# Attention scores and values in two groups a pair of heads instead of five, in a one-core attention and expert kernel

**Trace summary.** One profiled execution on the slowest core, in us unless ns is written; L12 is line 12 of the kernel. 1 busy time (PEld: TensorE's weight loads), 2 busy tenths in 40 slices (PEclk: granted clock), 3 DMA queues, 4 the chain that ended last, 5 costly groups with the idle time before them and its releaser, 6 DMA issues.

```text
span 1056.9 us, 23328 instructions
## 1 busy us (share of the span) xinstructions
PE 994.3 (94%) x8871; PEld 684.2 (65%) x8871; DVE 874.1 (83%) x1730; ACT 670.4 (63%) x1077; POOL 606.8 (57%) x593
## 2 busy tenths in 40 slices
PE   4999989999998999999999999999999999999884
PEld 2675565666665767676767676767676676767563
DVE  5678748898989998988998879898888899889972
ACT  1342445766666677777677868676878766776551
POOL 0311538888897565565756374756475666557421
PEclk9999999999999999999999999999999999999896
DMA  9301214443433353543544353545253335445530
GB/s 259 95 2 46 55 52 110 109 98 96 104 101 97 99 147 83 134 98 83 123 123 119 98 136 83 121 107 139 71 129 89 88 98 138 101 91 126 137 106 21
DMA packets 77951, 108.65 MB, mean 103 GB/s; under 512 B 15853, under 2 KB 46445, under 8 KB 77712
## 3 DMA queue, kind: packets, MB, share of 16 engines
q1 hardware_dynamic: 72768, 104.50, 38.8%
q0 software_dynamic: 5072, 2.67, 1.9%
HBM read 31.61 MB, written 11.36 MB: 41 GB/s over the span
## 4 chain that ended last, share of the span: by engine, by line
PE 74%; DVE 11%; POOL 4%; DMA 4%; issue 3%; ACT 2%; SPq 2%; POOLq 0%; DVEq 0%; ACTq 0%
PE PS L713 20%; PE PS L521 19%; PE PS L742 18%; PE PS L516 6%; PE PS L564 2%; PE PS L567 2%; PE PS L574 2%; DVE PS L1304 2%; DMA U<-H_d 2%; POOL U L1407 1%; SPq L461 1%; POOL xe_d L1439 1%; POOL Kt L1410 1%; DVE U L1271 1%; PE PS L537 1%
## 5 line engine op out<-in xcount | busy, mean ns | idle before, releaser
L713 PE MATMUL PS<-Qt,Kt 64*128 64x256 f32 (+1 forms) x2560 | 295.4, 370 | 8.1 <-DVE U L1271 7.1
L713 PEld LDWEIGHTS PS<-Qt,Kt 64*128 64x128 f32 x2560 | 219.6, 187 | 81.4 <-issue 51.7
L742 PE MATMUL PS<-U 128*64 128x256 f32 (+1 forms) x1792 | 191.6, 354 | 11.4 <-ACT U L899 11.4
L888 ACT ACTIVATE U<-PS 128x1024 f32<-128x1024 f32 x192 | 188.2, 1016 | 11.1 <-PE PS L713 8.1
L884 ACT ACTIVATE U<-U 128x768 f32<-128x768 f32 x128 | 107.7, 841 | 113.1 <-DVE U L1271 112.9
L742 PEld LDWEIGHTS PS<-U 128*64 128x64 f32 x1792 | 121.6, 138 | 87.6 <-issue 32.1
L1407 POOL TENSOR_TENSOR U<-U,consts 128x512 f32<-128x512 f32 x96 | 125.1, 1303 | 88.7 <-DMA U<-U 88.7
L1304 DVE SCALAR_TENSOR_TENSOR PS<-U,ES,PS 128x512 f32<-128x512 f32 x192 | 144.8, 754 | 17.7 <-ACT U L888 8.7
L1271 DVE SCALAR_TENSOR_TENSOR U<-PS,U 128x768 f32<-128x768 f32 x128 | 119.5, 953 | 42.6 <-PE PS L713 35.5
L1429 POOL TENSOR_SCALAR_AFFINE_SELECT U<-U 128x256 f32<-128x256 f32 x128 | 70.0, 547 | 105.4 <-ACT U L812 104.8
L1475 POOL TENSOR_TENSOR U<-U,SM 128x1024 f32<-128x1024 f32 x32 | 61.0, 1906 | 77.6 <-DVE SM L1324 77.5
(11 more groups left out here) (163 smaller groups left out, 1542.1 us busy)
## 6 DMA issues: line engine op xcount, KB each, us to landing
G<-U SPq DMA_DIRECT2D x512, 64.0 KB
U<-U SPq DMA_DIRECT2D x192, 128.0 KB, 2.4
U<-H_d SPq DMA_DIRECT2D x32, 512.0 KB
Kt<-Kt SPq DMA_DIRECT2D x32, 256.0 KB, 3.8
U<-in_w SPq DMA_DIRECT2D x21, 256.0 KB
acc<-in_x SPq DMA_DIRECT2D x4, 512.0 KB, 5.6
ye_d<-G SPq DMA_DIRECT2D x4, 512.0 KB, 8.3
U<-ye_d SPq DMA_DIRECT2D x4, 512.0 KB, 5.2
```

What stands on the lines that cost most here:

```text
L713: mm = te.matmul(bank[:, 256 * n:256 * n + 256 - lo], Kt[u % 2][(ki + hd) % 2][rows, 128 * j:128 * j + 128], Qt[p % 2][m // 2][rows, 256 * ...
L742: mm = te.matmul(P[4][64 * hd:64 * hd + 64, c + lo:c + 256], vt, A[s % NA][:, o:o + 256 - lo], start=i == 0 and n == 0, stop=i == m and n ...
L888: s.activation(A[n % NA], PS[:, first:first + 1024], ACT.Square, scale=0.125, bias=GUARD).then_inc(a_sq, 1)
```

**Starting point.**

| what | value |
| --- | --- |
| median of three runs | 1057.96 us |
| the profiled execution | 1058.96 us, span 1056.9 us |
| TensorE matmul busy | 994.3 us (94%) |
| VectorE busy | 874.1 us (83%) |
| ScalarE busy | 670.4 us (63%) |
| GpSimd busy | 606.8 us (57%) |
| share of the chain that ended last | TensorE 74%, VectorE 11%, GpSimd 4%, DMA 4% |
| mean granted TensorE clock | 0.985 of full speed |

**Task.**

```
x: (4, 1024, 128) f32;  xn = layernorm(x)
attention (16 query heads of 64, 8 key/value heads, causal):
  qkvg = xn @ w_attn;  q, k get a rotary embedding;  log_G = cumsum(log_sigmoid(6.906768 + gate))
  s = q @ k^T / 8
  logits = 2 * log(|s| + 1e-30) + log_G[t] - log_G[s], causal mask
  a = exp(logits - max(logits));  y = (a @ v) / (sum(a) + 1e-6)
  y = layernorm of each head of y * ln_w;  attention = y @ w_proj
experts: h = layernorm(xn) * ln_g + ln_b;  top 2 of 7 routed experts, capacity 366,
  silu(h @ W1) * (h @ W3) @ W2 each, and one shared expert
out = x + attention + experts
```

**Change tried.** Five steps of scores are issued together, then the side work, then the values, twice a pair. Within a pair off-diagonal steps of a query block may come ahead of its diagonal one (`STEPS`), the values are taken in an order of their own (`TAKEN`), and they now follow the scores of the same group (four steps' values in the first group of a pair, six in the second). The ring of squares has eight buffers. Diagonal squares count on a semaphore of their own, so that ScalarE may do them in another order than the off-diagonal ones. The routed experts run in pairs 9, 12, ..., 27 instead of 8, 10, 14, 16, 20, 22, 26, and the tick tables of all engines are new.

```
-PAIRS, NA, BATCH, HS = ((0, 1), (2, 3), (6, 7)), 4, 2, 130
+PAIRS, NA, BATCH, HS = ((0, 1), (2, 3), (6, 7)), 8, 5, 130
-PLACE_OF = (0, 1, 1, 1, 2, 2, 3, 3, 3, 3)
-FIRST_OF, END_OF = (0, 1, 4, 6), (1, 4, 6, 10)
+STEPS = ((1, 1), (1, 2), (0, 0), (1, 0), (2, 0), (2, 1), (3, 0), (3, 1), (3, 2), (3, 3))
+DIAGONAL, LATER = [STEPS.index((w, 0)) for w in range(4)], [k for k, step in enumerate(STEPS) if step[1]]
+SEARCHED = DIAGONAL[:1] + LATER
+TAKEN = (2, 0, 1, 3, 4, 5, 7, 8, 9, 6)
-EXPERT_PAIRS, EARLY = (8, 10, 14, 16, 20, 22, 26), 6
+EXPERT_PAIRS, EARLY = (9, 12, 15, 18, 21, 24, 27), 6
...
+def valued(s):
+    p, k = divmod(s, 10)
+    return 10 * p + TAKEN.index(k) + 1
+
+def searched(s):
+    p, k, w, m, i, _ = pair_of(s)
+    return 16 * p + MAXOPS[w] + (1 if m == 0 else 2 if i == 0 else 2 * i + 1)
...
+        def squared(s):
+            p, k, w, _, i, _ = pair_of(s)
+            return (a_sd, 4 * p + w + 1) if i == 0 else (a_so, 6 * p + sum(n > 0 for _, n in STEPS[:k + 1]))
...
-            def values(s):
+            def values(at):
+                s = at - at % 10 + TAKEN[at % 10]
...
+                pe.wait_ge(*squared(s))
                 for n, j in enumerate(blocks):
                     for hd in range(2):
-                        pe.wait_ge(a_sq, s + 1)
...
-                for n in range(max(s - BATCH, 0), min(s, 320)):
+                first, last = (s, s + 4) if s % 10 == 0 else (s - 1, s + 5)
+                for n in range(first, min(last, 320)):
                     values(n)
...
             def free(s):
                 if s >= NA:
-                    p, k, _, _, i, _ = pair_of(s - NA)
-                    ac.wait_ge(v_mx, 16 * p + MAX_DONE[k])
-                    ac.wait_ge(p_av, s - NA + 1)
+                    ac.wait_ge(v_mx, searched(s - NA))
+                    ac.wait_ge(p_av, valued(s - NA))
```

More of the change, by code:

```diff
@@ L32 @@
 ORDER = (0, 2, 1, 3)
-PLACE_OF = (0, 1, 1, 1, 2, 2, 3, 3, 3, 3)
-FIRST_OF, END_OF = (0, 1, 4, 6), (1, 4, 6, 10)
+STEPS = ((1, 1), (1, 2), (0, 0), (1, 0), (2, 0), (2, 1), (3, 0), (3, 1), (3, 2), (3, 3))
+DIAGONAL, LATER = [STEPS.index((w, 0)) for w in range(4)], [k for k, step in enumerate(STEPS) if step[1]]
+SEARCHED = DIAGONAL[:1] + LATER
+TAKEN = (2, 0, 1, 3, 4, 5, 7, 8, 9, 6)
 ES_AT = (0, 0, 64, 192)
-MAXOPS = (0, 1, 6, 9)
-MAX_DONE = (1, 3, 4, 6, 8, 9, 11, 12, 14, 16)
-EXPERT_PAIRS, EARLY = (8, 10, 14, 16, 20, 22, 26), 6
+MAXOPS = (0, 1, 6, 9, 16)
+EXPERT_PAIRS, EARLY = (9, 12, 15, 18, 21, 24, 27), 6
 PE_FIRST = [("xt", 22, 28.59, 4.36, 4, 2), ("gate", 31.08, 28, 0.97, 4, 2), ("ht", 32.16, 28.14, 5.08, 4, 2),
@@ L54 @@
               ("q", 232.63, 8.35, 0, 2, 1)]
-PE_AT = [(26.84, "max", 0), (19.37, "y", 0), (25.37, "y", 1), (44.39, "fin", 0), (45.84, "fin", 1), (51.07, "wp", 0),
[3 rows of a table removed]
[L59 to L76, removed]
+PE_AT = [(34.43, "max", 0), (19.9, "y", 0), (23.88, "y", 1), (51.85, "fin", 0), (58.3, "fin", 1), (59.31, "wp", 0),
[3 rows of a table added]
@@ new lines @@
+ACT_AT = [(12.8, "nt", 0), (27.18, "nt", 1), (-3.54, "decay", 0), (-3.53, "decay", 1), (5.4, "decay", 2),
+          (10.31, "decay", 3), (23.4, "y", 0), (31.69, "y", 1), (54.54, "fin", 0), (55.63, "fin", 1),
+          (43.3, "ysq", 0), (8.58, "xe", 0), (21.82, "up", 0), (23.77, "up", 1), (25.18, "up", 2), (44.23, "up", 3),
+          (61.99, "down", 0), (-22.23, "k", 0), (-21.67, "k", 1), (-10.3, "q", 0), (-10.17, "q", 1), (-9.65, "v", 0),
+          (10.34, "v", 1), (5.99, "square", 0), (6.69, "square", 1), (13.39, "square", 2), (13.44, "square", 3),
+          (13.8, "square", 4), (13.89, "square", 5), (7.75, "weigh", 0), (10.73, "weigh", 1), (12.4, "weigh", 2),
+          (14.9, "weigh", 3)]
@@ new lines @@
+DVE_AT = [(23.72, "fold", 0), (27.44, "max", 0), (49.5, "wp", 0), (54.22, "wp", 1), (27.9, "sum", 0),
+          (32.03, "var", 0), (34, "root", 0), (34.29, "root", 1), (37.4, "root", 2), (28.36, "up", 4),
+          (33.13, "up", 5), (41.31, "up", 6), (43.43, "up", 7), (-29.32, "k", 0), (-27.97, "k", 1), (-18.98, "q", 0),
+          (-16.07, "q", 1), (-1.12, "scale", 0), (-0.78, "scale", 1), (-0.64, "scale", 2), (4.39, "scale", 3),
+          (0.13, "top", 0), (4.37, "top", 1), (5.3, "top", 2), (5.41, "top", 3), (8, "top", 4), (8.38, "top", 5),
+          (11.39, "top", 6)]
@@ L77 @@
+POOL_AT = [(51.94, "combine", 0), (66.52, "combine", 1), (67.43, "combine", 2), (-5.62, "select", 0),
+           (-4.73, "select", 1), (-2.85, "select", 2), (1.22, "select", 3), (-16.1, "vs", 1), (-6.13, "vs", 2),
+           (3.66, "vs", 3), (30.16, "n1", 0), (38.34, "n2", 0), (-21.4, "k", 0), (-15.9, "k", 1), (-15.66, "q", 0),
+           (-9.41, "q", 1)]
+SCATTER_AT = [14 * c / 5 for c in range(64 - EARLY)]
 GATES_AT = [SCATTER_AT[32 - EARLY] - 1]
 SP_FIRST = [("row", 0), ("swapk", 0), ("swapq", 0), ("keys", 0)]
-SP_AT = [(-2.12, "rows", 0), (6.13, "rows", 1), (7.47, "rows", 2), (8.39, "rows", 3), (-28.09, "swapk", 0),
-         (-20.83, "swapq", 0), (-17.52, "keys", 0), (-15.94, "row", 0), (7.46, "weights", 0), (7.8, "weights", 1)]
+SP_AT = [(-1.59, "rows", 0), (8.46, "rows", 1), (9.68, "rows", 2), (11.17, "rows", 3), (-29.72, "swapk", 0),
+         (-25.73, "swapq", 0), (-11.27, "keys", 0), (-14.53, "row", 0), (-10.6, "weights", 0), (4.79, "weights", 1)]
@@ L107, in pair_of, with taken_of @@
     p, k = divmod(s, 10)
-    w = PLACE_OF[k]
+    w, i = STEPS[k]
     m = ORDER[w]
-    i = k - FIRST_OF[w]
     return p, k, w, m, i, ((2 * m, 2 * m + 1) if i == 0 else (2 * i - 2, 2 * i - 1))
+def valued(s):
[4 more added lines that the diff above has]
+    return 16 * p + MAXOPS[w] + (1 if m == 0 else 2 if i == 0 else 2 * i + 1)
+def taken_of(w, off):
+    return [n for n, k in enumerate(TAKEN) if STEPS[k][0] == w and (STEPS[k][1] or not off)]
 def wanted(kind, i, p):
@@ L230, in block_program @@
         Qt = [[sb(f"Qt{i}{half}", 512) for half in range(2)] for i in range(2)]
+        AX_ = sb("AX", 1024 * (NA - 6))
         NU = 25920
@@ L245, in block_program @@
         RAWq, SWPq, RAWk = (take(1024) for _ in range(3))
-        take = carve(5120)
+        take = carve(3072)
+        MORE = [take(1024) for _ in range(2)] + [AX_[:, 1024 * i:1024 * i + 1024] for i in range(NA - 6)]
         SWPk = take(1024)
@@ L249, in block_program @@
         Vt = [take(1024) for _ in range(2)]
-        A = [take(1024) for _ in range(NA)]
+        A = [take(1024) for _ in range(4)] + MORE
         RUN = [take(512) for _ in range(2)]
@@ L297, in block_program @@
             "a_xt a_ht a_silu a_wv a_wp a_ex a_hs a_es a_e1")
-        a_sq, a_rq, a_rk, a_v, a_d, a_nt, a_y, a_ysq, a_yt, a_xet, a_esilu, a_ye = sems(
-            "a_sq a_rq a_rk a_v a_d a_nt a_y a_ysq a_yt a_xet a_esilu a_ye")
+        a_so, a_sd, a_rq, a_rk, a_v, a_d, a_nt, a_y, a_ysq, a_yt, a_xet, a_esilu, a_ye = sems(
+            "a_so a_sd a_rq a_rk a_v a_d a_nt a_y a_ysq a_yt a_xet a_esilu a_ye")
         v_z, v_st, v_ag, v_rs, v_xc, v_hn, v_gt, v_add, v_hl, v_one = sems(
@@ L320, in read_out @@
                 p, k, w, m, at, _ = pair_of(i)
-                return (v_t, 4 * p + w + 1) if at == 0 else (a_sq, i + 1)
+                return (v_t, 4 * p + w + 1) if at == 0 else squared(i)
             if kind == "q":
@@ L456, in rows @@
                 sp.wait_ge(s_zy, 64)
-                sp.wait_ge(v_mx, 16 * p + MAX_DONE[END_OF[w] - 1])
+                sp.wait_ge(v_mx, 16 * p + MAXOPS[w + 1])
                 if p:
@@ L723, in values @@
                 c = 256 * (w % 2)
-                if i == 0 and w % 2 == 0:
-                    if un == 0:
+                turns = taken_of(w, False)
+                begins, ends = at % 10 == turns[0], at % 10 == turns[-1]
+                if at % 10 in (0, 4):
+                    if at == 0:
                         pe.wait_ge(v_add, 8)
                     else:
-                        pe.wait_ge(a_nt, un // 2)
+                        pe.wait_ge(a_nt, 2 * p + w // 2)
                 if i == 0:
@@ L742, in values @@
                         mm = te.matmul(P[4][64 * hd:64 * hd + 64, c + lo:c + 256], vt, A[s % NA][:, o:o + 256 - lo],
-                                       start=i == 0 and n == 0, stop=i == m and n == 1)
+                                       start=begins and n == 0, stop=ends and n == 1)
                 mm.then_inc(p_av, 1)
@@ L883, in square @@
                     ac.wait_ge(v_t, 4 * p + w + 1)
-                    s.activation(a_, a_, ACT.Square).then_inc(a_sq, 1)
+                    s.activation(a_, a_, ACT.Square).then_inc(a_sd, 1)
                 else:
@@ L888, in square @@
                     s.activation(A[n % NA], PS[:, first:first + 1024], ACT.Square, scale=0.125,
-                                 bias=GUARD).then_inc(a_sq, 1)
+                                 bias=GUARD).then_inc(a_so, 1)
             for kind, a, b in spread(ACT_FIRST):
@@ L900, in _ @@
                 elif kind == "square":
-                    square(10 * p + i)
+                    square(10 * p + LATER[i])
```

(20 more changed lines are left out.)

**After the run.** Run time went down by 2.8%.

The changed kernel takes 1029.09 us (four runs, 1028.96 to 1029.42) against 1058.2 us before: a ratio of 0.9722, 95% interval 0.9706 to 0.9737. The profiled span falls from 1056.9 to 1027.0 us, by 29.9 us.

A forecast was written before the change was run, and what follows sets the result against it. The prediction took TensorE to bound the kernel over all the pairs. Some 33 us gained over 32 pairs from fewer rounds and merged side work, less 7 us for waits, gave 1032 us, range 1012 to 1052 us.

The forecast's parts named there:

- TensorE bounds the kernel: Over all the pairs, TensorE's two largest waits are 7.1 and 4.6 us, so only a shorter stream gains time.
- A round of scores and values costs 0.32 us beyond its work: In TensorE's stream, 0.21 us for scores and 0.11 for values; five rounds a pair become two, saving 0.96 us a pair.
- merged side work: On TensorE, side work issued in fewer groups may give another 0.05 to 0.1 us a pair, an estimate.
- Five scores in a row find their banks: In each group, the fourth step finds its banks free if readers start at once, with about 1 us to spare.
- the slower outcome that the prediction named: A bank or square late in most groups: 0.9 us in each of 64, 58 us, about 1083 us; slower: chance 0.09.
- 7 us given back as waits: New waits from scores in a row, values following their own scores and a busier VectorE take back 7 us, an estimate.

**Why the prediction was right.**

**The main cause.** The time fell because TensorE changes the shape in which it uses its array (rows of contraction times columns of weights: 64 by 128 for scores, 128 by 64 for values and most side work) 192 times less, 191 instead of 383 times between the first scores and the last values. The same 8,127 matmuls then keep it busy 823.7 us instead of 858.6 (its stream), 34.9 us less, 0.18 us for a change. With two extra matmuls of 256 columns in 128 places the kernel took 1065.78 us when they had the shape of the scores beside them, and 1114.28 us when they had that of the values: 48.5 us for 256 changes of shape, 0.19 us each, of which 0.175 us is stream. For 192 changes that is 34 to 36 us, against 34.9 us found. The traces of these two kernels show the price in two pieces. Matmuls come in pairs here, whose two start together. The first pair of a new shape starts 0.10 us later than a pair of the same shape would, and its weights load only then (without a change they load 0.21 us ahead); the second pair starts 0.05 us late with 64 columns of weights and 0.10 us late with 128.

Summed over the borders in the traces before and after, what single matmuls start late by at changes of shape falls from 63 to 34 us, which is 29 of the 34.9 us. Another 3 us come from fewer waits between matmuls of one shape (5 instead of 20); each such wait makes the next starts some 0.2 us later than its idle time explains. Where no wait stands beside it, a change cost 0.16 us before and 0.17 us after.

The Trainium skill, in TensorEngine Tiling (Array Packing), Key Properties, says that a change of tiling mode, not of tile, drains the engine. The trace agrees in that a border between groups costs something only where the shape changes: between groups of one shape pairs start 0.21 us apart, as within a group. The Trainium skill, in TensorE: Matmul & The Clock Gate, Single matmul latency, puts the constant part of a lone bf16 matmul at about 166 ns at full clock, and the drain at about 175 ns at either clock. An estimate from these two figures is 0.17 us a change, 32 to 34 us for 192 of them. The measured 0.175 us of stream agrees with it in size; that it stands in two pieces is what the trace shows, and that the price is one such drain is not shown.

**TensorE bounds the kernel: right.** Its waits within the stretch were 24.7 us of 884 before, and the time followed its stream.

**A round of scores and values costs 0.32 us beyond its work: right, and a little low.** The prediction took the cost for that of changing from one kind of matmul to another, and that is the mechanism found. Three rounds less in each of 32 pairs of heads, with merged side work, were to give 33 us; the stream gave 34.9 us, 0.36 us for each of 96 rounds. How the prediction split it was less right: it gave 0.21 us to scores and 0.11 to values. The stream of scores shrank by 10.8 us, of values by 14.1 and of side work by 9.9, or 0.11, 0.15 and 0.10 us a round saved, as part of a change's price falls into the group ahead of it and part into the one behind it. That a round is the unit was right only because each round saved takes two changes of shape with it: borders between groups of one shape cost nothing. The clock has a small part at most. Its two levels are 1.2 and 2.4 GHz; the granted clock, as a share of full speed, is 0.79 over 148 to 156 us, 0.72 over 187 to 193 and 0.66 over 990 to 1000 us before, and 0.72 over 191 to 197 and 0.79 over 964 to 972 us after, each beside waits of TensorE of 2.0 to 4.9 us. Multiplied out, 6.8 us are lost before and 3.4 us after, so at most 3.4 us of the 34.9 are the clock's. The two kernels with extra matmuls of 256 columns have one such stretch each (0.79 over 193 to 201 and over 191 to 199 us), so the clock has no part in their difference.

**Five scores in a row find their banks: right.** With the order as it is, scores waited for squares in their banks only 2.0 us in all, in the first group. With the last two steps of values of each group issued behind the first two steps of scores of the next, which also adds 126 changes of shape, the waits rose by 56 us, 0.87 us for each of 64 groups, and the kernel took 1118.63 us. So the slower outcome that the prediction named, a wait of 0.9 us in most groups, is real and near; this schedule misses it. What the new tables, the orders of steps and values and the new places of the experts each do for the waits is not separated; in sum the waits stayed as they were (24.7 us before, 24.2 us after).

**7 us given back as waits: the place was wrong, and the size near by luck.** The 7 us was an estimate with no row behind it. The pairs gave back nothing. The tail, from the last values to the end, gave back 5.2 us: the experts' output is added eight times, 0.69 us each on VectorE, just when the last but one pair needs its root. With the experts one pair earlier the tail took 29.5 us instead of 35.2, though the pairs lost more and the kernel took 1049.61 us; 10.8 us of it was one wait for the first expert's tokens.

**Predicted 1032 us, measured 1029.09.** The forecast was a gain of 26 us; the profiled spans differ by 29.9 us and the medians by 29.1 us. Of the 4 us between 26 and 29.9 the stream gave about 2 us more than forecast, and the tail took back about 2 us less than the 7 set down.

A deeper ring alone left the old kernel at 1058.17 us (ratio 1.0001), so by itself it has no part in the gain; whether the larger groups need it no run shows.

**What to carry to other kernels.**

Where TensorE bounds the kernel and uses its array in several shapes, count the changes of shape in the timeline, not the groups: here each cost 0.17 to 0.19 us, and a border between groups of the same shape cost nothing by itself. Group by shape as far as banks and buffers allow, but reorder with the readers in view: two steps of values issued two scores later cost more in waits (56 us) than all that the grouping had gained. A piece of side work that is moved by one stage should be followed to the end of the kernel too, where nothing hides it.

**What the runs showed of the hardware.**

- The cost of a change of shape depends on what stands around it: 0.083 us of time (0.11 us of stream) with extra matmuls of eight columns, 0.19 us of time (0.175 us of stream) with 256 columns. The small probe understated it by half in time, and why is open.
- With 256 columns, pairs of matmuls of one shape start 0.21 us apart, also across a border between groups. Across a change of shape it is 0.31 us, and the second pair of the new shape follows the first after 0.26 us with 64 columns of weights and 0.31 us with 128. In the traces before and after and in those of the two kernels with extra matmuls of 256 columns, the load of a new shape's first weights starts with its first matmul; without a change a load starts 0.21 us ahead of its matmul.
- A wait of TensorE costs more than its idle time: 39 waits more between matmuls of one shape made the stream 11 us longer, 0.28 us each, and 44 waits more 10 us.
- Four small instructions of the full shape, 128 columns of weights and eight moving columns, took 0.55 us from start to start; in the scores' shape 0.14 us, in the values' shape 0.21 us.
- Four extra instructions of 256 columns in the scores' own shape cost 0.29 us of time a place (36.7 us for 128), less than the 0.43 us that an estimate from the stream's rate of 0.1075 us each gives; the waits shrank by 9.9 us and the scores beside them took 8.7 us less, which makes up the difference.
